# Four-layer mixed kernel: small attentions fed from SBUF, router ahead of the stores, additions and norms by group

## The chip, the cores and the metric

One core of one Trainium2 chip runs the whole program in one launch. The metric is the device time of that launch in microseconds. The engines are TensorE (PE), VectorE (DVE), ScalarE (ACT), GpSimd (POOL) and SyncE (SP), which issues nearly all DMAs.

## What is computed

Four layers act on x, 2 batches of 1024 tokens of width 128, in single precision. Each is

```python
xn = _layernorm(x, axis=-1)
x = x + attn(xn) + ffn(xn)
```

The attention branches differ: layer 1 a gated long convolution with a norm of its own and a residual (so xn is added too), layer 2 attention with 16 heads of width 64, layer 3 attention with 16 heads of width 8, rotary parts and a learned null key, layer 4 attention with 16 heads of width 8. The feed-forward branches of layers 1, 3 and 4 are mixtures of experts with a router, that of layer 2 is quantized to four bits. All attentions are causal.

## The kernel before, in words

`build` (L2026) calls stages one after the other; each opens an SBUF and PSUM scope and one block, whose end is a barrier of all engines. Inside a block each engine has its own in-order program, tied to the others by semaphores. x and xn stay in SBUF by tokens (16 tiles of 128), xnT and y by channels. A group is four tiles, 512 tokens; there are four.

`stage_norm` (L134) works on all 2048 tokens at once: mean, subtraction, square, sum, root on ACT, reciprocal, product, all with `norm_steps` (L111), where `link` makes DVE wait for each of its own steps. Then PE turns the 16 tiles and ACT and DVE copy them to xnT. `stage_add` (L173) turns y back on PE and adds it to x on DVE, in layer 1 after adding xn. `clear_semaphores` (L53) with its barrier stands between a layer's addition and the next norm. `stage_store` (L201) writes x out in one DMA. The convolution stage (L376) uses `norm_steps` by group.

The small attentions (`Heads.small`, layers 3 and 4) keep single precision by splitting q and k into three bf16 parts, high, middle and low, and stacking six copies of 8 rows each on the partitions: 48 rows of q (parts `Q_PARTS`) against 48 of k (`K_PARTS`). Row 96 of q holds the negative maxima, row 96 of k ones, so that the score matmul subtracts the maximum. `stage_project_small` (L998) projects q, k and v, splits them, and SP stores the parts in DRAM in the stacked order (L1043, 24 DMAs) and v (L1047). The same block then holds the router (`route_top2`, L620): its loads come behind the stores in SP's program (L643 to L645), its logits (L654) behind the projections in PE's.

`stage_attend` (L1181 and on) goes over 8 units of four heads (G = 4) of one batch, with two buffers of q, k and v, one for each batch. In each unit PE scores keys against two halves of the queries. Before a unit can be scored, its row maxima must be known: "trials" (L1452) score each block once, DVE reduces it (L1675), PE turns the maxima (L1466), DVE copies them (L1690), and SP moves them into row 96 of q (`put_max`, L1361). Trials of the next unit are woven into PE's program between the scores of this one; the last of a unit's second half fall into the first part of the unit itself. At the first score of each half PE waits for that half's maxima (`max_in`). SP's program for a unit, and what it does at the start:

```python
def unit(i, b, is_last):
    put_max(i, b, 1)
    put_max(*((i + 1, 0) if b else (i, 1)), 0)
    if not is_last:
        sp.wait_ge(scored, NSLOT * (u + 1))
        load_qk(i + 1, b)
        sp.wait_ge(weighed, E_RING + NS * (u + 1))
        load_v(i + 1, b)
```

At the start it issues `load_qk` and `load_v` for both buffers, then the first `put_max`. In the third layer `load_v` has four more DMAs, one for each null row (L1355).

Of the kernel before, what the change touches and what calls it, by code (L numbers as in the profile page):

```python
# [6 lines left out]
F32 = mybir.dt.float32  # L7
# [124 lines left out]


def stage_norm(c, tag):  # L134

    nc = c.nc
    with c.scope() as s:
        scratch = s.sb(f"{tag}_sq", [P, TILES, P])
        stat = s.sb(f"{tag}_stat", [P, 6, TILES])
        tp = [s.ps(f"{tag}_tp{g}", [P, GRP]) for g in range(GROUPS)]  # L140
        step_done, var_ready, root_ready = s.sem(f"{tag}_step"), s.sem(f"{tag}_var"), s.sem(f"{tag}_root")
        xn_ready, turned = s.sem(f"{tag}_xn"), s.sem(f"{tag}_turned")
        block = s.block()

        @block.vector
        def _(dve):
            before_root, after_root = norm_steps(nc, dve, step_done, c.x[:, :, :], c.xn[:, :, :], scratch[:, :, :], stat, [0])
            before_root().then_inc(var_ready, 1)
            dve.wait_ge(root_ready, 1)
            after_root().then_inc(xn_ready, 1)  # L150
            for g in range(1, GROUPS, 2):
                dve.wait_ge(turned, g + 1)
                nc.vector.tensor_copy(c.xnT[:, g * GRP:(g + 1) * GRP], tp[g][:, :])

        @block.scalar
        def _(act):
            act.wait_ge(var_ready, 1)
            nc.scalar.activation(stat[:, 4, :], stat[:, 3, :], ACT.Sqrt).then_inc(root_ready, 1)
            for g in range(0, GROUPS, 2):
                act.wait_ge(turned, g + 1)  # L160
                nc.scalar.activation(c.xnT[:, g * GRP:(g + 1) * GRP], tp[g][:, :], ACT.Copy)

        @block.tensor
        def _(pe):
            pe.wait_ge(xn_ready, 1)
            for t in range(TILES):
                g, k = divmod(t, GRP // P)
                ins = nc.tensor.transpose(tp[g][:, k * P:(k + 1) * P], c.xn[:, t, :], c.ident[:, :])
                if k == GRP // P - 1:
                    ins.then_inc(turned, 1)  # L170


def stage_add(c, tag, also_xn):  # L173

    nc = c.nc
    with c.scope() as s:
        tp = [s.ps(f"{tag}_tp{g}", [P, GRP // P, P]) for g in range(GROUPS)]
        turned, res_added = s.sem(f"{tag}_turned"), s.sem(f"{tag}_res")
        block = s.block()

        @block.tensor
        def _(pe):
            for t in range(TILES):
                g, k = divmod(t, GRP // P)
                ins = nc.tensor.transpose(tp[g][:, k, :], c.y[:, t * P:(t + 1) * P], c.ident[:, :])  # L185
                if k == GRP // P - 1:
                    ins.then_inc(turned, 1)

        @block.vector
# [186 lines left out]
def stage_conv_branch(c, rows):  # L376
# [5 lines left out]
    with c.scope() as s:  # L382
# [1820 lines left out]
```

## Time and profile before

| | |
|---|---|
| median of 3 runs | 2515.43 us (2512.89 to 2517.22) |
| profiled execution | 2514.48 us |
| its span, first to last instruction | 2512.7 us |
| PE busy | 2003.6 us, 80% |
| DVE busy | 1663.0 us, 66% |
| ACT busy | 1205.3 us, 48% |
| GpSimd busy | 850.7 us, 34% |
| mean granted clock | 0.902 of full speed |
| DMA | 157.08 MB, 24.3% of 16 engines' span |

Busy shares are means over stages that have different limits; the timelines by engine tell what each stage waits for. Times in the rows are from the span's start. "SPq" and "PEq" are the queues' own instructions; "+3 forms" means several shapes under one line. A merged row gives the time from the first start to the last end of xN instructions.

### The profile page before, as it was taken

How to read it: one execution, taken by the hardware profiler on the slowest of the kernel's cores; microseconds unless marked ns; L12 is line 12 of the kernel's file. 1: busy time of each engine (PE TensorE's matmuls, PEld its weight loads, DVE VectorE, ACT ScalarE, POOL GpSimd, SP SyncE). 2: the span in 40 equal slices, each digit the busy share in tenths (PEclk: the TensorE clock that was granted, in tenths of full speed). 3: DMA queues.
4: the chain of work that ended last, by engine and by line, in shares of the span. 5: the costliest groups of instructions: out<-in, count | busy, mean ns of one | idle time of the engine just before them, and what ended most of it. 6: DMA issues, size and time to landing. Idle time of an engine off the chain costs nothing. (4 is left out here: it accounts for less than half of the span.)

```text
span 2512.7 us, 39899 instructions
## 1 busy us (share of the span) xinstructions
PE 2003.6 (80%) x11265; PEld 1234.7 (49%) x11265; DVE 1663.0 (66%) x3073; ACT 1205.3 (48%) x2549; POOL 850.7 (34%) x701
## 2 busy tenths in 40 slices
PE   5699997559999999999823344999987359999898
PEld 3267776236666666666511222444435224443676
DVE  6879999435555555555488754676638357775798
ACT  1055554326666666666511120566664216666554
POOL 0357675126666666665600030000004300000475
PEclk9899999769999999999956765899998659999999
DMA  1066663530000000000000034011104421110564
GB/s 37 0 144 144 141 151 82 185 127 29 30 28 19 30 28 30 28 25 24 17 9 1 0 123 112 22 38 27 42 14 88 171 49 34 35 37 22 123 147 105
DMA packets 84323, 157.08 MB, mean 63 GB/s; under 512 B 11856, under 2 KB 49648, under 8 KB 76832
## 3 DMA queue, kind: packets, MB, share of 16 engines
q1 hardware_dynamic: 83536, 155.47, 24.3%
q8 instruction: 34, 0.56, 0.1%
q10 hardware_dynamic: 720, 0.79, 0.1%
q14 instruction: 33, 0.27, 0.0%
HBM read 116.04 MB, written 39.98 MB: 62 GB/s over the span
## 5 line engine op out<-in xcount | busy, mean ns | idle before, releaser
L1603 ACT ACTIVATE a_e_sb<-a_ps 128x512 f32<-128x512 f32 (+3 forms) x1168 | 532.5, 494 | 470.1 <-PE a_ps L1493 245.4
L1675 DVE TENSOR_REDUCE a_neg_max_sb<-a_pm 128x1 f32<-128x512 f32 (+3 forms) x1152 | 574.7, 550 | 125.8 <-PE a_pm L1454 70.4
L1409 POOL TENSOR_TENSOR a_e_lo_sb<-a_e_sb,a_e_hi_sb 128x512 fp32r<-128x512 f32 (+3 forms) x384 | 384.0, 1008 | 274.5 <-ACT a_e_hi_sb L1592 271.7
L1490 PE MATMUL a_ps<-a_q_sb,a_k_sb 97*128 97x512 bf16 (+11 forms) x1536 | 460.1, 346 | 6.1 <-ACT a_e_sb L1603 5.5
L1452 PE MATMUL a_pm<-a_k_sb,a_q_sb 96*128 96x512 bf16 (+7 forms) x1152 | 381.7, 365 | 34.6 <-DMA a_k_sb<-a_k_parts 21.9
L934 POOL TENSOR_TENSOR e_hidden_sb<-e_prod_sb,e_share_sb 128x512 f32<-128x512 f32 x224 | 336.5, 1522 | 159.4 <-DVE e_prod_sb L898 125.8
L1490 PEld LDWEIGHTS a_ps<-a_q_sb,a_k_sb 97*128 97x128 bf16 (+2 forms) x1536 | 204.6, 144 | 165.5 <-ACT a_e_sb L1603 110.7
L907 DVE TENSOR_TENSOR e_hid_lo_sb<-e_hidden_sb,e_hid_hi_sb 128x512 fp32r<-128x512 f32 x224 | 268.2, 1199 | 0.1
L926 POOL MEMSET e_hidden_sb<- 128x1 f32 x3 | 0.3, 102 | 774.1 <-POOLq L73 774.1
L860 ACT ACTIVATE e_silu_sb<-e_pg 128x512 f32<-128x512 f32 x224 | 134.1, 599 | 198.0 <-PE e_pu L790 197.9
L1452 PEld LDWEIGHTS a_pm<-a_k_sb,a_q_sb 96*128 96x128 bf16 (+1 forms) x1152 | 148.8, 132 | 122.6 <-DVE a_neg_max_sb L1675 62.8
L1592 ACT ACTIVATE a_e_hi_sb<-a_e_sb 128x512 fp32r<-128x512 f32 (+3 forms) x384 | 197.8, 515 | 0.0
L1511 PE MATMUL a_po<-a_e_hi_sb,a_vv_sb 128*65 128x512 f32 (+3 forms) x384 | 174.2, 454 | 3.0 <-POOL a_e_lo_sb L1409 2.9
L1454 PE MATMUL a_pm<-a_above_b_sb,a_ident_b_sb 128*128 128x128 bf16 x768 | 176.5, 232 | 0.0
L1493 PE MATMUL a_ps<-a_below_b_sb,a_ident_b_sb 128*128 128x128 bf16 x768 | 171.4, 226 | 0.0
L898 DVE TENSOR_TENSOR e_prod_sb<-e_pu,e_silu_sb 128x512 f32<-128x512 f32 x224 | 153.4, 685 | 26.3 <-ACT e_silu_sb L860 26.3
L1446 PE MATMUL a_pm<-xn_channels,a_w_sb 128*128 128x512 f32 x256 | 134.7, 631 | 42.9 <-DMA a_w_o_sb<-in_a_w_out 42.9
L1519 PE MATMUL a_po<-a_e_sb,a_vv_sb 128*32 128x512 f32 (+3 forms) x1536 | 164.4, 501 | 0.0
L1666 DVE TENSOR_TENSOR a_q_sb<-a_pm,a_q_sb 64x512 fp32r<-64x512 f32 x64 | 43.7, 683 | 181.3 <-ACT a_q_sb L1578 181.3
L870 ACT ACTIVATE e_hid_hi_sb<-e_hidden_sb 128x512 fp32r<-128x512 f32 x224 | 139.7, 624 | 2.9 <-POOL e_hidden_sb L934 2.7
L1511 PE MATMUL a_po<-a_e_lo_sb,a_vv_sb 128*65 128x512 f32 (+3 forms) x384 | 129.2, 337 | 0.0
L1511 PE MATMUL a_po<-a_e_hi_sb,a_vlo_sb 128*65 128x512 f32 (+3 forms) x384 | 129.1, 336 | 0.0
(305 smaller groups left out, 3391.1 us busy)
## 6 DMA issues: line engine op xcount, KB each, us to landing
e_share_sb<-e_shares SPq DMA_DIRECT2D x112, 512.0 KB, 6.3
a_v_rows<-a_v_hi_sb SPq DMA_DIRECT2D x2, 4160.0 KB, 18.7
a_v_low_rows<-a_v_lo_sb SPq DMA_DIRECT2D x2, 4160.0 KB, 27.7
a_vv_sb<-a_v_rows SPq DMA_DIRECT2D x32, 260.0 KB, 2.7
a_vlo_sb<-a_v_low_rows SPq DMA_DIRECT2D x32, 260.0 KB, 2.9
a_v_rows<-a_v_sb SPq DMA_DIRECT2D x2, 4096.0 KB, 12.9
a_vv_sb<-a_v_rows SPq DMA_DIRECT2D x16, 512.0 KB
e_gu_sb<-in_e_w SPq DMA_DIRECT2D x56, 128.0 KB, 5.5
```

The source lines that it names most:

```text
L907: nc.vector.tensor_tensor(h_lo[par][:, columns(g)], hidden[:, g, :], h_hi[par][:, columns(g)].bitcast(F32), ALU.subtract).then_inc(hidden_ ...
L934: nc.gpsimd.tensor_tensor(hidden[:, g, :], prod[g % 2][:, :], share[par][:, columns(g)], ALU.mult).then_inc(hidden_done, 1)
L1409: nc.gpsimd.tensor_tensor(e_lo[n % E_RING][:, lo:], e[n % E_RING][:, 0, lo:], e_hi[n % E_RING][:, lo:].bitcast(F32), ALU.subtract).then_in ...
L1452: ins = nc.tensor.matmul(bank[:, 0:hi - lo], lhs, k[b][0:lead, 0, g, lo:hi], start=True, stop=not diag)
L1454: ins = nc.tensor.matmul(bank[:, t * P - lo:hi - lo], ident_b[:, :], above_b[:, :], start=False, stop=True)
L1490: ins = nc.tensor.matmul(bank[:, lo - first:], k[b][0:terms[m], m, g, t * P:(t + 1) * P], q[b][0:terms[m], m, half, g, lo - first:], start ...
L1493: ins = nc.tensor.matmul(bank[:, lo - first:lo - first + P], ident_b[:, :], below_b[:, :], start=False, stop=True)
L1511: ins = nc.tensor.matmul(po[half][0:h.out_rows, lo:], lhs[b][:, 0, t, :], rhs[st % E_RING][:, lo:], start=st in (0, H0) and lhs is v and r ...
L1519: ins = nc.tensor.matmul(po[half][g * h.out_rows:(g + 1) * h.out_rows, lo:], lhs, e[st % E_RING][:, 0 if t == NULL else g, lo:], start=st ...
L1592: nc.scalar.activation(e_hi[n % E_RING][:, lo:], e[n % E_RING][:, 0, lo:], ACT.Copy).then_inc(e_rounded, 1)
L1603: nc.scalar.activation(e[st % E_RING][:, g, lo:], ps[n % RING][:, lo:], ACT.Exp, scale=scale).then_inc(exp_done, 1)
L1675: nc.vector.tensor_reduce(out=dst, in_=bank[:, 0:hi], op=ALU.max, axis=AX.X, negate=True).then_inc(trial_read, 1)
```

## The change

Four things are done. The norm works by group with the statistics operations of DVE (`bn_stats`, `bn_aggr`), and the addition of y stands in the same stage, ahead of each group's norm; in layer 1 GpSimd adds xn. The output is stored by group. The router's loads stand behind the projection's loads. The bf16 parts and v of the small attentions stay in SBUF; the stores are gone, and each unit's operands are put together by SP from those tiles, 8 partitions at a time, in a loop written out rather than one of registers.

```diff
-def norm_steps(nc, dve, step_done, src, dst, scratch, stat, count):
+def norm_steps(nc, dve, step_done, src, dst, work, tiles, count):
     def before_root():
-        link(nc.vector.tensor_reduce(out=stat[:, 0, :], in_=src, op=ALU.add, axis=AX.X))
-        link(nc.vector.tensor_scalar(stat[:, 1, :], stat[:, 0, :], 1.0 / P, None, ALU.mult))
-        link(nc.vector.tensor_tensor(dst, src, over_last(stat[:, 1, :], P), ALU.subtract))
-        link(nc.vector.tensor_tensor(scratch, dst, dst, ALU.mult))
-        link(nc.vector.tensor_reduce(out=stat[:, 2, :], in_=scratch, op=ALU.add, axis=AX.X))
-        return nc.vector.tensor_scalar(stat[:, 3, :], stat[:, 2, :], 1.0 / P, EPS, ALU.mult, ALU.add)
+        for t in here:
+            ins = nc.vector.bn_stats(work.stats[:, t, :], src[:, t, :])
+        link(ins)
+        for t in here:
+            ins = nc.vector.bn_aggr(work.both[:, t, :], work.stats[:, t, :])
+        link(ins)
+        return nc.vector.tensor_scalar(work.var[:, tiles], work.both[:, tiles, 1], EPS, None, ALU.add)
     def after_root():
-        link(nc.vector.reciprocal(stat[:, 5, :], stat[:, 4, :]))
-        return nc.vector.tensor_tensor(dst, dst, over_last(stat[:, 5, :], P), ALU.mult)
+        link(nc.vector.reciprocal(work.inverse[:, tiles], work.root[:, tiles]))
+        for t in here:
+            ins = nc.vector.tensor_scalar(dst[:, t, :], src[:, t, :], work.both[:, t, 0:1], work.inverse[:, t:t + 1], ALU.subtract, ALU.mult)
+        return ins
...
+def stage_norm(c, tag, add_y, also_xn):
...
+        if also_xn:
+            @block.gpsimd
+            def _(pool):
+                for g in range(GROUPS):
+                    nc.gpsimd.tensor_tensor(c.x[:, group(g), :], c.x[:, group(g), :], c.xn[:, group(g), :], ALU.add).then_inc(xn_added, 1)
...
+            def before(g):
+                if also_xn:
+                    dve.wait_ge(xn_added, g + 1)
+                if add_y:
+                    dve.wait_ge(y_turned, g + 1)
+                    count[0] += 1
+                    nc.vector.tensor_tensor(c.x[:, group(g), :], ty[g][:, :, :], c.x[:, group(g), :], ALU.add).then_inc(step_done, 1)
+                    dve.wait_ge(step_done, count[0])
+                halves[g][0]().then_inc(var_ready, 1)
...
+            before(0)
+            for g in range(GROUPS):
+                if g + 1 < GROUPS:
+                    before(g + 1)
+                after(g)
...
 def stage_store(c):
...
+            for g in range(GROUPS):
+                sp.wait_ge(added, g + 1)
+                here = slice(g * PER, (g + 1) * PER)
+                sp.dma_start(out[:, here, :], c.x[:, here, :]).then_inc(stored, 16)
...
 stage_project_small:
+            load_route(sp)
-                                dst = rows[:, k * h.width:(k + 1) * h.width, b, :]
-                                sp.dma_start(dst, part[name][p][:, b, :]).then_inc(stored, 16)
...
-            sp.dma_start(h.v, v[:, :, :, :]).then_inc(stored, 16)
-            sp.wait_ge(stored, n + 16)
...
 stage_attend:
             def load_qk(i, b):
                 for g in range(G):
-                    head = bass.ds(i * G + g, 1)
-                    sp.dma_start(q[b][0:h.rows, 0, :, g, :], h.q[head, :, b, :].rearrange("g r (x n) -> (g r) x n", x=2)).then_inc(qk_in[b][g], 16)
-                    sp.dma_start(k[b][0:h.rows, 0, g, 0:h.keys], h.k[head, :, b, :].rearrange("g r n -> (g r) n")).then_inc(qk_in[b][g], 16)
+                    head = slice((i * G + g) * W, (i * G + g + 1) * W)
+                    for n in range(6):
+                        here = slice(n * W, (n + 1) * W)
+                        sp.dma_start(q[b][here, 0, :, g, :], h.part["q"][Q_PARTS[n]][head, b, :].rearrange("r (x n) -> r x n", x=2)).then_inc(qk_in[b][g], 16)
+                        sp.dma_start(k[b][here, 0, g, 0:h.keys], h.part["k"][K_PARTS[n]][head, b, :]).then_inc(qk_in[b][g], 16)
...
-            with sp.Fori(0, last) as i:
-                for b in range(2):
-                    unit(i, b, False)
+            if h.small:
+                for i in range(last):
+                    for b in range(2):
+                        unit(i, b, False)
...
-        QK_LOADS, V_LOADS = 32, 16 * (1 + G * h.null if h.small else 2)
+        QK_LOADS, V_LOADS = 192, 16 * (1 + G * h.null if h.small else 2)
...
 build:
         experts(0, rows)
-        stage_add(c, "s0", also_xn=True)
         c.clear_semaphores()
-        stage_norm(c, "n1")
+        stage_norm(c, "n1", add_y=True, also_xn=True)
```

Below is how instructions stand in the two programs (tile names as in the code, then the shape; waits in brackets by semaphore, whose names are those of its first use). First SP in the projection and router stage of the third layer, before:

```order
L1043 DMA a_k_parts<-a_k_part_sb 16x8x1025 x3
L1043 DMA a_k_parts<-a_k_part_sb 16x8x1025 [waits cv_zeroed]
L1043 DMA a_k_parts<-a_k_part_sb 16x8x1025
L1047 DMA a_v_rows<-a_v_sb 128x8192 [waits r0_rows,r0_turned]
L641 UNCONDITIONAL_BRANCH [waits cv_step]
L643 DMA r_w_sb<-in_r_w 128x8
L644 DMA r_bias_sb<-in_r_b 128x8
L645 DMA r_lower_sb<-in_lower 128x64
L235 DMA e_shares<-r_shares_sb 8x512 [waits cv_proj_d]
```

And in the changed kernel:

```order
L1084 DMA a_sin_sb<-in_sin 128x1024
L1087 DMA a_k_full_sb<-in_a_k_null 128x1 x2
L686 DMA r_w_sb<-in_r_w 128x8
L687 DMA r_bias_sb<-in_r_b 128x8
L688 DMA r_lower_sb<-in_lower 128x64
L691 UNCONDITIONAL_BRANCH
L281 DMA e_shares<-r_shares_sb 8x512 [waits cv_spec_r]
L281 DMA e_shares<-r_shares_sb 8x512 x3
L283 DMA e_shares<-in_ones 16x256
```

The loads of the router's weights moved from behind 24 stores and the store of v to directly behind the null keys' loads; the stores are gone.

SP in a steady unit of the third layer's attention, before, from a unit's two maxima on (ISA rows compute addresses):

```order
L1359 REGISTER_ALU
L1361 DMA a_q_sb<-a_max_rows_sb 1x16x128 [waits e0_prod_done]
L1359 ISA
L1361 DMA a_q_sb<-a_max_rows_sb 1x16x128 [waits e0_prod_done]
L1375 ISA
L1343 ISA [waits e0_w_rounded]
L1343 DMA a_q_sb<-a_q_parts 48x2x512
L1344 ISA
L1344 DMA a_k_sb<-a_k_parts 48x1025
```

And now, the end of one unit's loads, its v and null loads, the two maxima, and the next unit's first loads:

```order
L1385 DMA a_q_sb<-a_q_part_sb 8x2x512
L1386 DMA a_k_sb<-a_k_part_sb 8x1025
L1393 DMA a_vv_sb<-a_v_sb 128x4x256 [waits e0_w_split]
L1399 DMA a_vn_sb<-in_a_v_null 1x32 x4
L1405 DMA a_q_sb<-a_max_rows_sb 1x16x128 [waits e0_silu_done] x2
L1385 DMA a_q_sb<-a_q_part_sb 8x2x512 [waits e0_x_split]
L1386 DMA a_k_sb<-a_k_part_sb 8x1025
```

The order of loads and maxima is kept; between the wait for the scores and the v load there were 8 DMAs of 48 partitions, and are 48 of 8 partitions.

DVE in the first norm, before:

```order
L120 TENSOR_REDUCE n_stat_sb<-x_tokens 128x16
L121 TENSOR_SCALAR n_stat_sb<-n_stat_sb 128x16 [waits n0_step]
L122 TENSOR_TENSOR xn_tokens<-x_tokens,n_stat_sb 128x2048 [waits n0_step]
L123 TENSOR_TENSOR n_sq_sb<-xn_tokens 128x2048 [waits n0_step]
L124 TENSOR_REDUCE n_stat_sb<-n_sq_sb 128x16 [waits n0_step]
L125 TENSOR_SCALAR n_stat_sb<-n_stat_sb 128x16 [waits n0_step]
L128 RECIPROCAL n_stat_sb<-n_stat_sb 128x16 [waits n0_root]
L129 TENSOR_TENSOR xn_tokens<-xn_tokens,n_stat_sb 128x2048 [waits n0_step]
```

And now, the first two groups' statistics and the first group's product:

```order
L132 BN_STATS n_stats_sb<-x_tokens 128x6 x4
L135 BN_AGGR n_both_sb<-n_stats_sb 128x2 [waits n0_step]
L135 BN_AGGR n_both_sb<-n_stats_sb 128x2 x3
L137 TENSOR_SCALAR n_var_sb<-n_both_sb 128x4 [waits n0_step]
L132 BN_STATS n_stats_sb<-x_tokens 128x6 x4
L135 BN_AGGR n_both_sb<-n_stats_sb 128x2 [waits n0_step]
L135 BN_AGGR n_both_sb<-n_stats_sb 128x2 x3
L137 TENSOR_SCALAR n_var_sb<-n_both_sb 128x4 [waits n0_step]
L140 RECIPROCAL n_inverse_sb<-n_root_sb 128x4 [waits n0_root]
L142 TENSOR_SCALAR xn_tokens<-x_tokens,n_both_sb,n_inverse_sb 128x128 [waits n0_step]
```

Eight instructions over all tiles became some fourteen for each group, and the next group's statistics stand ahead of this group's product.

## Rows read from the trace of the kernel before

**Rows 1.** Windows: us; busy (count) of PE, PEld, DVE, ACT, POOL; clock; DMA share; GB/s.

```profile
1653.00:1665.80 12.80, 11.70 (x126) 5.95 (x122) 8.39 (x21) 7.35 (x18) 0.00 (x0) 1.00 0.40 105
1665.80:1689.50 23.70, 23.47 (x200) 10.24 (x196) 17.31 (x37) 15.88 (x34) 0.00 (x0) 1.00 0.01 2
2129.30:2141.10 11.80, 10.80 (x103) 5.33 (x101) 8.72 (x21) 6.94 (x18) 0.00 (x0) 1.00 0.40 116
```

**Rows 2.** Timeline of SP, third layer's attention: start us, us, queue, line, operation.

```profile
1652.57 0.34 SPq L1343 DMA_DIRECT2D a_q_sb<-a_q_parts  x1
...
1658.26 1.27 SPq L1355 DMA_DIRECT2D a_vn_sb<-in_a_v_null  x4
1660.78 14.22 SPq L1361 DMA_DIRECT2D a_q_sb<-a_max_rows_sb  x2
```

**Rows 3.** Timelines of PE and SP: second half of a unit, loads of the fourth layer.

```profile
1665.82 0.40 PE L1484 MATMUL a_ps<-a_q_sb,a_k_sb 97*32 97x512 bf16 x4
...
2129.29 0.34 SPq L1343 DMA_DIRECT2D a_q_sb<-a_q_parts  x1
...
2141.14 0.39 PE L1490 MATMUL a_ps<-a_q_sb,a_k_sb 97*128 97x512 bf16 x1
```

**Rows 4.** Timelines of SP, DVE and PE: start of the third layer's attention.

```profile
1547.55 0.35 SPq L1337 DMA_DIRECT2D a_above_sb<-in_mask_above  x1
...
1560.36 0.17 DVE L1680 SCALAR_TENSOR_TENSOR a_neg_max_sb<-a_pm,a_neg_max_sb 128x16 f32<-128x16 f32 x1
...
1578.48 0.62 PE L1484 MATMUL a_ps<-a_q_sb,a_k_sb 97*32 97x512 bf16 x4
```

**Rows 5.** Lines by source: duration ns min/median/max; last row: landing of L1361.

```profile
L1355 SPq DMA_DIRECT2D a_vn_sb<-in_a_v_null x32: 228/234/366, 1552.7 to 1805.7; - x32
...
L235 SPq DMA_DIRECT2D e_shares<-r_shares_sb x20: 283/295/309, 1543.8 to 2030.5; - x20
...
L1343 SPq DMA_DIRECT2D a_q_sb<-a_q_parts x64: 316/329/1389, 1548.4 to 2266.3; - x64
...
L1361 SPq DMA_DIRECT2D a_q_sb<-a_max_rows_sb x96: 502/590/802, 538.6 to 2303.4; - x96
...
DMA to landing us min/median/max: 1.6/1.6/3.5
```

**Rows 6.** Timeline of SP: the sixteen stores of router rows.

```profile
2025.46 5.38 SPq L235 DMA_DIRECT2D e_shares<-r_shares_sb  x16
```

**Rows 7.** Timeline of PE: v projections and router logits, third and fourth layer.

```profile
1498.43 2.93 PE L1069 MATMUL a_pv<-a_wv_sb,xn_channels 128*128 128x128 f32 x12
1522.95 6.99 PE L654 MATMUL r_pl<-r_w_sb,xn_channels 128*128 128x8 f32 x32 [21.59 <-DMA r_lower_sb<-in_lower]
...
1976.41 5.05 PE L1069 MATMUL a_pv<-a_wv_sb,xn_channels 128*128 128x128 f32 x24 [6.40 <-ACT a_v_sb L1111]
...
2004.60 7.00 PE L654 MATMUL r_pl<-r_w_sb,xn_channels 128*128 128x8 f32 x32 [23.15 <-DMA r_lower_sb<-in_lower]
```

**Rows 8.** Windows: the first norm; addition and norm of layers 1 and 3.

```profile
7.84:25.09 17.25, 3.67 (x16) 3.27 (x16) 13.43 (x10) 2.65 (x4) 0.00 (x0) 1.00 0.00 0
428.18:451.33 23.15, 7.07 (x32) 6.44 (x32) 18.20 (x15) 2.69 (x4) 0.00 (x0) 0.57 0.00 0
1933.86:1956.78 22.92, 7.32 (x32) 6.51 (x32) 16.20 (x14) 2.69 (x4) 0.00 (x0) 0.50 0.00 1
```

**Rows 9.** Timeline of DVE: two casts of 128x128, one addition of a group.

```profile
1550.99 0.23 DVE L1626 CAST a_above_b_sb<-a_above_sb 128x128 bf16<-128x128 f32 x1 [7.18 <-DMA a_below_sb<-in_mask_below]
1551.13 0.22 DVE L1627 CAST a_below_b_sb<-a_below_sb 128x128 bf16<-128x128 f32 x1
...
1934.98 0.69 DVE L197 TENSOR_TENSOR x_tokens<-s_tp,x_tokens 128x512 f32<-128x512 f32 x1 [1.43 <-PE s_tp L185]
```

**Rows 10.** Windows: an idle stretch of PE and what follows it.

```profile
1484.60:1493.80 9.20, 0.62 (x6) 0.42 (x4) 9.03 (x8) 5.96 (x5) 0.00 (x0) 0.76 0.36 113
1493.80:1497.40 3.60, 3.60 (x13) 2.90 (x13) 2.23 (x2) 1.53 (x7) 0.00 (x0) 0.50 0.94 294
```

More of the change, by code:

```diff
@@ L145, in _ @@
         @block.vector
         def _(dve):
[L147 to L153, printed above, removed]
+            count = [0]
@@ new lines, in _ @@
+            halves = [norm_steps(nc, dve, step_done, c.x, c.xn, work, group(g), count) for g in range(GROUPS)]
+            def before(g):
[7 more added lines that the diff above has]
+                halves[g][0]().then_inc(var_ready, 1)
@@ L155, in _, with after, place @@
+            def after(g):
+                dve.wait_ge(root_ready, g + 1)
+                halves[g][1]().then_inc(xn_ready, 1)
+            before(0)
[3 more added lines that the diff above has]
+                after(g)
         @block.scalar
         def _(act):
-            act.wait_ge(var_ready, 1)
-            nc.scalar.activation(stat[:, 4, :], stat[:, 3, :], ACT.Sqrt).then_inc(root_ready, 1)
-            for g in range(0, GROUPS, 2):
+            def place(g):
@@ L160, in _ @@
                 act.wait_ge(turned, g + 1)
-                nc.scalar.activation(c.xnT[:, g * GRP:(g + 1) * GRP], tp[g][:, :], ACT.Copy)
+                nc.scalar.activation(c.xnT[:, g * GRP:(g + 1) * GRP], tx[g][:, :], ACT.Copy)
+            for g in range(GROUPS):
+                act.wait_ge(var_ready, g + 1)
+                nc.scalar.activation(work.root[:, group(g)], work.var[:, group(g)], ACT.Sqrt).then_inc(root_ready, 1)
+                if g >= 2:
+                    place(g - 2)
+            for g in range(GROUPS - 2, GROUPS):
+                place(g)
@@ L645, in _ @@
         sp.dma_start(lower[:, :, :], c.dram["lower"].to_broadcast([P, E, E])).then_inc(loaded, 16)
-        sp.wait_ge(rows_ready, GROUPS)
-        parts = [(slice(g * GRP, (g + 1) * GRP), shares[32 * g:32 * g + E, :]) for g in range(GROUPS)]
-        store_rows(sp, c, rows, parts, E, copies, 2 * copies if copies == 1 else copies, stored)
-    @block.tensor
-    def _(pe):
-        pe.wait_ge(loaded, 48)
-        for t in range(TILES):
-            ins = nc.tensor.matmul(pl[:, t, :], c.xnT[:, t * P:(t + 1) * P], w[:, :], start=True, stop=True)
-        ins.then_inc(logits_ready, 1)
-        pe.wait_ge(share_ready, 1)
-        for t in range(TILES):
-            g, k = divmod(t, GRP // P)
-            ins = nc.tensor.matmul(pt[32 * g:32 * g + E, k * P:(k + 1) * P], share[:, t, :], c.ident[:, :], start=True, stop=True)
-            if k == GRP // P - 1:
-                ins.then_inc(turned, 1)
@@ L1009, in stage_project_small @@
         rest = {n: s.sb(f"{tag}_{n}_rest", list(full[n].shape)) for n in "qk"}
-        part = {n: [s.sb(f"{tag}_{n}_part{i}", list(full[n].shape), BF16) for i in range(3)] for n in "qk"}
-        v = s.sb(f"{tag}_v", [P, HEADS, TILES, h.out_rows])
+        part, v = h.part, h.v_all
         pq = [s.ps(f"{tag}_pq{i}", [P, GRP]) for i in range(2)]
@@ L1388, in _ @@
                 put_max(0, 0, half)
-            with sp.Fori(0, last) as i:
-                for b in range(2):
-                    unit(i, b, False)
+            if h.small:
+                for i in range(last):
+                    for b in range(2):
+                        unit(i, b, False)
+            else:
+                with sp.Fori(0, last) as i:
+                    for b in range(2):
+                        unit(i, b, False)
             for b in range(2):
                 unit(last, b, True)
-        QK_LOADS, V_LOADS = 32, 16 * (1 + G * h.null if h.small else 2)
+        QK_LOADS, V_LOADS = 192, 16 * (1 + G * h.null if h.small else 2)
         @block.gpsimd
```

222 lines of the change are left out of this document (117 added, 105 removed).

## The prediction, made before the changed kernel was run

> **What bounds the kernel now.** The kernel is one long chain of stages with a barrier between each two, so no single engine's share tells what an edit is worth. I read the busy time by stretches first. In a steady unit of the third layer's attention (a unit is four heads of one batch) TensorE works 11.70 of 12.80 us in the first half and 23.47 of 23.70 in the second, at full clock; DVE has 8.39 and 17.31 [rows 1]. A unit is thus bound by TensorE, whose in-order program mixes scores, weighted sums and the next units' trial maxima. Anything that makes TensorE wait there is paid in full. Then I read SP's timeline [rows 2]: right after the last score of a unit (1652.57) it issues eight q and k loads, a v load and four null rows, up to 1659.53, and only then, at 1660.78, the row of maxima for the second half of the unit that TensorE is already scoring. TensorE starts that second half at 1665.82; in the fourth layer's attention loads start at 2129.29 and the second half at 2141.14 [rows 3]. So the maxima have 13.25 us (third layer) and 11.85 us (fourth) from the first load to their use. Today there is slack; the change fills just this stretch. Last, the timelines of the router's stage and the norms [rows 7, 8].
>
> **The change part by part.** The profiled execution took 2514.5 us, span 2512.7; the median of the three runs is 2515.4, 0.9 more. The sum is made against 2514.5. No change means within 0.2%, 5 us, about what a measurement can tell.
>
> *Router ahead of the stores, stores gone.* SP stored the parts and then v, and only then loaded the router's weights. TensorE ended its v projections at 1498.43+2.93 = 1501.36 and began the router's logits at 1522.95; in the fourth layer 1981.46 and 2004.60 [rows 7]. Now the three loads stand behind the projection weights, 20 us early, and the logits follow directly: minus 21.6 and minus 23.1. DVE and ACT have nothing left by then that lasts longer. The 32 logit matmul halves took 6.99 us each layer after an idle TensorE; following work directly, part runs at 2.4 GHz: minus 2 each (0 to 3.5). Sum **minus 49** (45 to 52).
>
> *Addition and norm fused.* Three of the four places where a norm stands, from the second on with the addition ahead of it, lasted 17.25, 23.15 and 22.92 us, DVE busy 13.4 to 18.2 [rows 8]; the third layer's is like the last. Now a group of four tiles takes four statistics, four aggregations, four tensor_scalar of 128x128, and small linked steps. No row shows the first two. Nearest: casts of 128x128 follow each other by 0.14 us, an operation of 128x128 alone lasts 0.23 [rows 9]. I take 0.19, 0.12 (an input of six columns) and 0.20, between the two, and 0.42 for the linked steps: 2.5 us a group (2.1 to 3.5 with 0.14 or 0.26 for all twelve), plus 0.69+0.04 for the addition [rows 9]. Four groups: 10 us without addition, 12.9 with. Behind the last group stand four transposes and a copy, 2 us; ahead of the first, the semaphore clearing, which only moves, and four transposes of y, some 2 us. So 12.2 for 17.25, and about 17.6 for the others: minus 5, 5.5 and 5.2, and for the third layer's, whose transposes may run at the faster clock already, minus 4. GpSimd's addition of xn in layer 1 leads DVE by a group and hides. In the convolution DVE drops below TensorE's own work (taps, logits): minus 1.3. The output leaves in four pieces, the last a quarter of the bytes: I estimate minus 2. Sum **minus 23** (8 to 31).
>
> *Operands put together out of SBUF.* A unit's q and k now come in 48 DMAs of 8 partitions where 8 DMAs of 48 rows did. What counts is how fast SP issues. Bounds: the cheapest DMA here, one row of 128 bytes, lasts 0.234 us; the only SBUF to SBUF copies, the maxima, 0.502 at least, 0.590 in the median [rows 5]. The nearest in partitions, row length and direction of the source is the store of router rows, 8x512 single: 0.295 each, and sixteen in a row 5.38 us, a pitch of 0.34 [rows 5, 6]. The q loads have one dimension more, as those of L1343, whose shortest is 0.316. I take **0.345**, and keep 0.27 and 0.54 (duration plus the 0.04 gap) for the cases below. 48 x 0.345 = 16.6 us. The third layer adds v and four null rows, 1.5 us; the fourth v, 0.43. The maxima land 1.6 us after issue [rows 5]. They arrive at 16.6+1.5+0.1+1.6 = 19.8 and 18.7 us, so TensorE waits 6.6 and 6.9 us. Nothing gives this back: ACT and DVE live off TensorE's program, in which the next trials stand behind the waiting score; the new loads themselves are all in before it resumes. After a stretch of 9.2 us in which TensorE worked only 0.62, the granted clock was 0.50, that is 1.2 GHz, for the next 3.6 us [rows 10]. At most half of that time is lost, 1.8 us; TensorE also waits for others then, so I take 1.2 us a wait (0 to 1.8). The loads follow six of eight units: 6 x 7.8 + 6 x 8.1 = **plus 95**.
>
> *Start of each attention.* SP loads both buffers before the first maxima. The first unit's trials run on DVE: those of half 0 ended 12.8 us after SP's start (1560.36 against 1547.55) and the first score came after 30.9 [rows 4]. Now the fourth head's operands are issued by 0.9+16.6, land some 2.5 later, and its four trials and the null step take 2.4: 22.4, so plus 9.6. The maxima row, behind 96 loads, is issued at 37 and lands by 39 to 41, level with that. Fourth layer alike: **plus 19** together. The v loads out of SBUF, and the loop written out on SP, I cost at nothing: the v load is waited for a unit later, and SP stood waiting most of each unit, 14.22 us lying between two maxima alone [rows 2].
>
> Here a rule speaks the other way. The Trainium skill, "DMA: Bandwidth & Descriptors", section "Issuing engines are not separate DMA queues", calls the sequencer's time to start DMAs "usually small relative to the DMA itself". By it the 95 and 19 would be near nothing; the rows, 0.34 us of issue sixteen times over, speak against it where many small DMAs precede an urgent one.
>
> Sum: 2514.5 - 49 - 23 + 95 + 19 = **2557**.
>
> **The rivals.**
> Slow issue: copies from SBUF to SBUF cost what the only such rows show, 0.502+0.04. For it: same memories on both sides. Against: those have 16 partitions gathered into one, these keep their shape. 48 x 0.54 = 25.9; waits of 15.9 and 16.2, with the clock 17.1 and 17.4, six each: 207; starts 26 each: 52; 2514.5 - 72 + 259 = 2701.
> Cheap issue, the faster side: 8 partitions cost hardly more than one, 0.27 a DMA. Then 13.0 us, waits of 3.0 and 3.3, no clock lost, 38; starts 12; 2514.5 - 72 + 50 = 2493. It decides from a pitch of 0.29 down. Against: sixteen equal pieces at 0.34.
> No wait at all, where issue is free: 2514.5 - 72 = 2443. For it: SP has idle time in every unit. Against: that time lies behind the urgent maxima, not ahead of them [rows 2]. The rule cited above belongs here.
> The fusion saves nothing, if the short DVE operations cost 0.3 each: 2557 + 23 = 2580. That is the part that would not do what it says; rows 9 make it unlikely.
>
> **How the numbers follow.** The forecast, with pitches of 0.31 to 0.42, holds 2510 to 2607 (0.31 without clock loss and the best norm, 0.42 gives waits of 10.1): chance 0.64, of which 0.03 ends within 0.2%. Slow issue 0.17, no gain in the norm 0.04, cheap issue 0.10, none waited for 0.05. Of cheap issue 0.02 ends within 0.2%, where some clock is lost. So same is 0.03+0.02 = 0.05, faster 0.08+0.05 = 0.13, slower 0.61+0.17+0.04 = 0.82. The range 2508 to 2690 leaves out both fast rivals and the far end of slow issue, under 0.2.
>
> **What would show it.** In the profile after: SP's q and k copies 0.34 us apart, and 16 to 17 us of them at the start of each unit; TensorE waiting for the DMA of the maxima at the second half's first score, 6 to 7 us, in six units of each attention; units some 8 us longer than 12.80+23.70 = 36.5 us in the third layer [rows 1]; router logits directly behind the v projections; norms of 12 and 17.6 us. Units unchanged would refute the main term, and a pitch of 0.5 or more the size.

## The result

The changed kernel takes 2877.26 us, median of 4 runs (2871.84 to 2878.93), against 2516.32 (2512.89 to 2521.43) before: ratio 1.1429, 95% interval 1.1403 to 1.1454. It is slower, as forecast, but by 361 us, where the forecast had 42 and its range ended at 2690.

The profiled execution took 2878.5 us, with a span of 2876.7 and a mean clock of 0.848 (0.902 before). TensorE is busy for 2042.2 us, 39 more than before, and 71% of the span: the new time is waiting.

SP's timeline of one steady unit of the third layer's attention, whose loads begin at 1883.60 (start us, us, queue, line, operation):

```profile
1883.60 0.77 SPq L1385 DMA_DIRECT2D a_q_sb<-a_q_part_sb  x1
1884.41 0.69 SPq L1386 DMA_DIRECT2D a_k_sb<-a_k_part_sb  x1
...
1918.28 0.67 SPq L1386 DMA_DIRECT2D a_k_sb<-a_k_part_sb  x1
1918.99 0.69 SPq L1393 DMA_DIRECT2D a_vv_sb<-a_v_sb  x1
1919.72 1.58 SPq L1399 DMA_DIRECT2D a_vn_sb<-in_a_v_null  x4
1921.35 0.57 SPq L1405 DMA_DIRECT2D a_q_sb<-a_max_rows_sb  x1
```

The same copies by source line (duration in ns, min/median/max):

```profile
L1385 SPq DMA_DIRECT2D a_q_sb<-a_q_part_sb x384: 712/720/1269, 1508.2 to 2636.2; - x192
```
```profile
L1386 SPq DMA_DIRECT2D a_k_sb<-a_k_part_sb x384: 655/667/792, 1509.0 to 2637.0; - x192
```

TensorE's timeline in that unit, with the idle time before each row and what ended it:

```profile
1902.78 0.28 PE L1501 MATMUL a_pm<-a_k_sb,a_q_sb 96*128 96x128 bf16 x1 [6.39 <-DMA a_k_sb<-a_k_part_sb]
...
1923.14 0.62 PE L1533 MATMUL a_ps<-a_q_sb,a_k_sb 97*32 97x512 bf16 x4 [17.78 <-DMA a_q_sb<-a_max_rows_sb]
```

And windows of it: the wait, and two stretches behind it (us; busy of PE, PEld, DVE, ACT, POOL; clock):

```profile
1896.00:1923.00 27.00, 2.97 (x22) 1.39 (x20) 1.96 (x4) 1.11 (x4) 0.00 (x0) 0.59 0.17 40
1923.00:1928.00 5.00, 4.86 (x26) 1.91 (x26) 1.96 (x4) 2.58 (x5) 0.00 (x0) 0.50 0.00 0
1928.00:1932.00 4.00, 4.00 (x46) 2.22 (x48) 2.70 (x7) 2.84 (x6) 0.00 (x0) 1.00 0.00 0
```

The 48 copies take 35.3 us, a pitch (from one start to the next) of 0.735 us, where 0.345 was forecast. The row of maxima is issued 37.75 us after the unit's first load, where it was 8.2 before [rows 2], and the second half starts at 39.54, where it was 13.25 [rows 3]. TensorE is idle for 24 us of this unit, 6.39 ahead of the second head's operands and 17.78 ahead of the maxima, and comes out at the half clock. Units last 65.6 us in the third layer and 62.6 in the fourth (means of the last five intervals between v loads), where 36.8 and 33.5 stood.

The router did what was forecast. TensorE's timeline of the third layer, to set beside [rows 7]:

```profile
1474.81 8.18 PE L1109 MATMUL a_pv<-a_wv_sb,xn_channels 128*128 128x128 f32 x28 [8.58 <-ACT a_v_sb L1151]
1482.79 6.83 PE L701 MATMUL r_pl<-r_w_sb,xn_channels 128*128 128x8 f32 x32
```

So did the norm. DVE's timeline of one group of the first norm, to set beside [rows 8, 9]:

```profile
12.08 0.86 DVE L132 BATCH_NORM_STATS2 n_stats_sb<-x_tokens 128x6 f32<-128x128 f32 x4
12.98 0.38 DVE L135 BATCH_NORM_AGGREGATE n_both_sb<-n_stats_sb 128x2 f32<-128x6 f32 x4
13.39 0.17 DVE L137 TENSOR_SCALAR n_var_sb<-n_both_sb 128x4 f32<-128x4 f32 x1
13.47 0.17 DVE L140 RECIPROCAL n_inverse_sb<-n_root_sb 128x4 f32<-128x4 f32 x1
13.68 1.11 DVE L142 TENSOR_SCALAR xn_tokens<-x_tokens,n_both_sb,n_inverse_sb 128x128 f32<-128x128 f32 x4
```

The next group's statistics begin at 14.71, so a group takes 2.63 us (2.5 forecast).

Where the 364.0 us between the two profiled executions lie (us, stage by stage from the two timelines):

| | change | forecast |
|---|---|---|
| four norms with additions | -4.6, -5.5, -3.9, -5.2 | -5, -5.5, -4, -5.2 |
| convolution; output | -5.6; -2.9 | -1.3; -2 |
| routers of layers 3 and 4 | -21.0, -26.2 | -23.6, -25.1 |
| attentions of layers 3 and 4 | +216.1, +220.8 | +56.4, +58.2 |
| experts of layer 3 | +2.1 | 0 |

All but the attentions together gave 73 us, where 72 were forecast. Nearly the whole error stands in one row, that of the attentions.

### The profile page after: what moved, and what is told of

It reads as the page before. It is cut to its first block and busy times, and to the rows that moved or that the text cites. A ratio compares the mean times of both kernels' runs of the same rounds, so it can differ in the third digit from the quotient of the medians.

```text
span 2876.7 us, 40385 instructions
## 1 busy us (share of the span) xinstructions
PE 2042.2 (71%) x11262; PEld 1241.9 (43%) x11265; DVE 1647.7 (57%) x3280; ACT 1217.2 (42%) x2569; POOL 855.3 (30%) x705
## 5 line engine op out<-in xcount | busy, mean ns | idle before, releaser
L1652 ACT ACTIVATE a_e_sb<-a_ps 128x512 f32<-128x512 f32 (+3 forms) x1168 | 538.6, 493 | 855.8 <-PE a_ps L1542 341.1
L1724 DVE TENSOR_REDUCE a_neg_max_sb<-a_pm 128x1 f32<-128x512 f32 (+3 forms) x1152 | 580.6, 551 | 558.6 <-PE a_pm L1503 503.9
L1539 PE MATMUL a_ps<-a_q_sb,a_k_sb 97*128 97x512 bf16 (+11 forms) x1536 | 475.1, 356 | 132.3 <-DMA a_q_sb<-a_max_rows_sb 126.5
L1501 PE MATMUL a_pm<-a_k_sb,a_q_sb 96*128 96x512 bf16 (+7 forms) x1152 | 396.8, 379 | 178.8 <-DMA a_k_sb<-a_k_part_sb 168.2
L1503 PE MATMUL a_pm<-a_above_b_sb,a_ident_b_sb 128*128 128x128 bf16 x768 | 186.4, 243 | 0.0
L1568 PE MATMUL a_po<-a_e_sb,a_vv_sb 128*32 128x512 f32 (+3 forms) x1536 | 172.3, 524 | 0.0
## 6 DMA issues: line engine op xcount, KB each, us to landing
a_v_low_rows<-a_v_lo_sb SPq DMA_DIRECT2D x2, 4160.0 KB, 28.1
```

Source lines behind the costliest of these rows:

```text
L1501: ins = nc.tensor.matmul(bank[:, 0:hi - lo], lhs, k[b][0:lead, 0, g, lo:hi], start=True, stop=not diag)
L1503: ins = nc.tensor.matmul(bank[:, t * P - lo:hi - lo], ident_b[:, :], above_b[:, :], start=False, stop=True)
L1539: ins = nc.tensor.matmul(bank[:, lo - first:], k[b][0:terms[m], m, g, t * P:(t + 1) * P], q[b][0:terms[m], m, half, g, lo - first:], start ...
L1568: ins = nc.tensor.matmul(po[half][g * h.out_rows:(g + 1) * h.out_rows, lo:], lhs, e[st % E_RING][:, 0 if t == NULL else g, lo:], start=st ...
L1652: nc.scalar.activation(e[st % E_RING][:, g, lo:], ps[n % RING][:, lo:], ACT.Exp, scale=scale).then_inc(exp_done, 1)
L1724: nc.vector.tensor_reduce(out=dst, in_=bank[:, 0:hi], op=ALU.max, axis=AX.X, negate=True).then_inc(trial_read, 1)
```

## The experiments

**The norms alone.** The router's loads are put behind the stores again, and q, k and v go through DRAM in the old shapes:

```diff
-                    for n in range(6):
-                        sp.dma_start(q[b][here, 0, :, g, :], h.part["q"][Q_PARTS[n]][head, b, :]...)
-                        sp.dma_start(k[b][here, 0, g, 0:h.keys], h.part["k"][K_PARTS[n]][head, b, :])
+                    sp.dma_start(q[b][0:h.rows, 0, :, g, :], h.q[head, :, b, :]...)
+                    sp.dma_start(k[b][0:h.rows, 0, g, 0:h.keys], h.k[head, :, b, :]...)
```


> Only the norms, the additions and the store by group; the router's loads stand behind the stores again, q, k and v go through DRAM and come in 48-row DMAs. Theory: what the six places gained in the profile of the changed kernel is this part's own (4.6 + 5.5 + 3.9 + 5.2 in the four norms, 5.6 in the convolution, 2.9 in the store, 27.7 us together), so the time is 2516 - 28 = 2488 us. Rival (my sum before the run, 23 us, is right and the convolution's 4 us more came from something else in the change): 2493. Rival (the norms gain nothing by themselves): 2516.

Measured: 2484.25 us (2481.11 to 2487.30), ratio 0.9876 (0.9857 to 0.9896), 29.7 us under the 2513.94 of the kernel before beside it. The norms, the additions and the store earn by themselves what their stages showed.

**The router's loads first as well**, with the stores behind them:

```diff
+            load_route(sp)
             n = 0
             for i, (name, parts, rows) in enumerate((("q", Q_PARTS, h.q), ("k", K_PARTS, h.k))):
...
-            load_route(sp)
```


> As the run before, but the router's loads stand ahead of the stores, which stay. Theory: what hid the gain in the changed kernel is the operands alone, and the two routers give 21.0 and 26.2 us with or without the stores, since SP is through with them before the shares are ready: 2488 - 47 = 2441 us, 3% under the kernel before. Rival (the stores must go for the router to gain, because SP still stands in them when the shares are ready): the attentions start as late as before, 2480 or more.

Measured: 2438.99 us (2436.80 to 2443.68), ratio 0.9695 (0.9679 to 0.9712), 3% under the kernel before and 45.3 under the last run, where the routers of the changed kernel gave 47.2. The stores never had to go: nearly all that they cost was their place ahead of three small loads. This is the fastest kernel of the study.

**Eight rows at a time, but from DRAM**, in the changed kernel's number and order:

```diff
-                        sp.dma_start(q[b][here, 0, :, g, :], h.part["q"][Q_PARTS[n]][head, b, :]...)
-                        sp.dma_start(k[b][here, 0, g, 0:h.keys], h.part["k"][K_PARTS[n]][head, b, :])
+                        sp.dma_start(q[b][here, 0, :, g, :], h.q[head, here, b, :]...)
+                        sp.dma_start(k[b][here, 0, g, 0:h.keys], h.k[head, here, b, :])
```


> As the run before, but a unit's q and k come from DRAM in 48 DMAs of 8 rows, in the changed kernel's order and number. Theory A (the pitch of 0.735 us is the price of a copy from SBUF to SBUF): issue falls to about 0.34, the waits are those of my forecast, 6.6 and 6.9 us a unit: 2441 + 95 + 19 = 2555 us (2535 to 2590). Theory B (it is the price of a DMA of eight rows or of many in a row, wherever the data lie): pitch 0.7 and about 2870 us. Either way TensorE waits in the second halves for the maxima.

Measured: 2585.43 us (2576.24 to 2589.77), ratio 1.0281 (1.0260 to 1.0302). SP's timeline, and the row of TensorE that waited:

```profile
1671.36 0.28 SPq L1403 DMA_DIRECT2D a_q_sb<-a_q_parts  x1
1671.69 0.30 SPq L1404 DMA_DIRECT2D a_k_sb<-a_k_parts  x1
...
1687.33 0.30 SPq L1404 DMA_DIRECT2D a_k_sb<-a_k_parts  x1
1687.67 0.38 SPq L1411 DMA_DIRECT2D a_vv_sb<-a_v_rows  x1
```
```profile
1692.02 0.62 PE L1551 MATMUL a_ps<-a_q_sb,a_k_sb 97*32 97x512 bf16 x4 [7.06 <-DMA a_q_sb<-a_max_rows_sb]
```

Forty-eight copies now take 16.3 us, a pitch of 0.34, and the wait is 7.06 us (6.6 forecast); in the fourth layer such a wait is 8.08 (6.9). The first score comes 40.3 us after SP's start, 9.6 more than in the run before, as forecast. With one end in DRAM the forecast's picture comes true; the number of copies and their eight rows do not make the pitch of 0.735. What the picture lacks is behind the wait (windows of this run: the wait, then two stretches after it):

```profile
1684.50:1691.20 6.70, 0.46 (x8) 0.00 (x0) 0.48 (x1) 0.00 (x0) 0.00 (x0) 0.84 0.38 108
1691.20:1695.00 3.80, 2.98 (x19) 1.09 (x20) 0.98 (x2) 1.15 (x2) 0.00 (x0) 0.50 0.00 0
1695.00:1700.00 5.00, 5.00 (x25) 1.91 (x23) 1.87 (x4) 2.32 (x5) 0.00 (x0) 0.57 0.00 0
```

The clock stays near 0.5 for some 8 us after the wait, where the forecast took the 3.6 us of [rows 10]. Those ended where the window was cut; the next one in the kernel before is still slow:

```profile
1497.40:1500.00 2.60, 2.60 (x10) 2.02 (x10) 0.00 (x0) 1.36 (x5) 0.00 (x0) 0.58 0.99 332
```

This unit lasts 47.1 us, 10.3 longer than 36.8, so 3.2 of them lie behind the wait. On the mean units are 9.6 us longer in the third layer and 10.5 in the fourth, where 7.8 and 8.1 were forecast: 25 us together. The expectation was short by 30 us against the median and by 21 against this profiled execution, the shortest of the four (2576.24).

**The price of a copy by itself.** A stage of its own ahead of the output, eight DMAs of each shape, each group waited for:

```diff
+            for i in range(8):
+                sp.dma_start(D[0:8, i, 0:1025], S[64:72, i, 0:1025]).then_inc(sem, 16)
+            sp.wait_ge(sem, 144)
...
```


> The kernel before with a stage of its own ahead of the output, in which SP issues 14 groups of eight DMAs, each group of one shape, ACT then one group and GpSimd one; the stage writes nothing that the output uses. Theory A (SBUF at both ends is what costs): the SBUF to SBUF groups of 8 rows last 0.6 to 0.75 us, the groups of 8 rows from or to DRAM 0.25 to 0.35. Theory B (the shape costs): all groups of 8x1025 last 0.6 to 0.75, those of 48 rows 0.33. Theory C (length of a row costs): 8x128 lasts 0.3 or less where 8x1025 lasts 0.67. The same group from ACT should last as from SP.

By source line (ns, min/median/max): SBUF to SBUF 8x1025; 8x2x512 as q's; one row of 128 elements; 128x1024; then from DRAM 8x1025 and 48x1025, to DRAM 8x1025 and 48x1025; last, GpSimd, 8x1025 SBUF to SBUF:

```profile
L2106 SPq DMA_DIRECT2D pr_dst_sb<-pr_src_sb x8: 624/624/758, 2526.4 to 2531.3; - x8
```
```profile
L2115 SPq DMA_DIRECT2D pr_q_sb<-pr_src_sb x8: 685/686/767, 2546.6 to 2551.8; - x8
```
```profile
L2121 SPq DMA_DIRECT2D pr_dst_sb<-pr_src_sb x8: 562/589/591, 2560.3 to 2564.7; - x8
```
```profile
L2130 SPq DMA_DIRECT2D pr_dst_sb<-pr_src_sb x8: 471/601/669, 2579.5 to 2584.1; - x8
```
```profile
L2133 SPq DMA_DIRECT2D pr_dst_sb<-pr_dr x8: 287/295/312, 2587.4 to 2589.8; - x8
```
```profile
L2139 SPq DMA_DIRECT2D pr_dst_sb<-pr_dr x8: 323/422/423, 2595.4 to 2598.6; - x8
```
```profile
L2142 SPq DMA_DIRECT2D pr_dw<-pr_src_sb x8: 269/295/297, 2602.8 to 2605.1; - x8
```
```profile
L2145 SPq DMA_DIRECT2D pr_dw<-pr_src_sb x8: 307/427/579, 2606.6 to 2609.9; - x8
```
```profile
L2159 POOL DMA_DIRECT2D pr_dst_sb<-pr_src_sb x8: 518/518/702, 2620.5 to 2624.3; - x8
```

A row of 256 bytes and a tile of 256 KB cost SP the same 0.6 us where both ends lie in SBUF, and 8x1025 costs 0.295 where one end is DRAM. With one end in DRAM 48 rows cost 0.42, so rows count there, where within SBUF 48 rows cost 0.592; even so each such copy is below every copy within SBUF in the median. Theory A stands; within SBUF q's extra dimension adds 0.06 and row length nothing (8x128 took 0.624 too). ACT, alone, took 0.631 for 8x1025.

A second stage of this kind asked what the two ends and two issuers do:

```diff
+            for i in range(8):
+                sp.dma_start(dw[0:8, i, 0:1025], dr[0:8, i, 0:1025]).then_inc(sem, 16)
...
+            act.wait_ge(sem, 272)
+            for i in range(8):
+                act.dma_start(D[16:24, i, 0:1025], S[64:72, i, 0:1025]).then_inc(act_sem, 16)
```


> A second stage of single shapes ahead of the output, which the output doesn't use: eight DMAs each of DRAM to DRAM 8x1025, of SBUF to SBUF 8x512 single precision, then SP and ACT eight copies of 8x1025 at the same time, then SP and GpSimd at the same time. Theory A (SBUF at both ends costs the issuer 0.62, whatever the type, and each issuer has its own time): DRAM to DRAM 0.3 or less, single precision 0.62, and both engines together still 0.62 and 0.63 each. Theory B (what costs is a part that the issuers share): with two at a time each copy lasts 1.2.

DRAM to DRAM; then SP and ACT at the same time:

```profile
L2108 SPq DMA_DIRECT2D pr_dw<-pr_dr x8: 585/586/717, 2527.8 to 2532.4; - x8
```
```profile
L2114 SPq DMA_DIRECT2D pr_dst_sb<-pr_src_sb x8: 624/625/702, 2540.9 to 2545.7; - x8
```
```profile
L2126 ACTq DMA_DIRECT2D pr_dst_sb<-pr_src_sb x8: 648/712/1473, 2540.9 to 2546.8; - x8
```

Theory A was wrong in one half: DRAM to DRAM costs 0.586 too, so it is two ends of the same kind that cost, not SBUF. It was right in the other: two issuers hardly slow each other (0.625 and 0.712, where each alone takes 0.624 and 0.631, not 1.2). SP beside GpSimd took 0.624 and 0.518, as alone, and single precision 8x512 within SBUF 0.625.

**The order of SP's program.** The changed kernel, with the second half's maxima after the 16th of the 48 copies:

```diff
                         sp.dma_start(k[b][here, 0, g, 0:h.keys], h.part["k"][K_PARTS[n]][head, b, :])...
+                        if middle and (g, n) == (1, 1):
+                            put_max(*middle, 1)
```


> The changed kernel, with the row of maxima for a unit's second half issued after 16 of the 48 copies, ahead of the other 32. Theory (two costs: the maxima stand behind 35 us of issue, and SP itself needs 48 x 0.735 + 3.5 = 38.8 us a unit): TensorE no longer waits some 18 us in the second half for the maxima, but the last head's copies land only 37 us after the unit's start, so its trials and the next unit's first maxima come at 41 to 43: units of 42 to 46 us where there were 65 and 62.5, 2600 to 2650 us. Rival (the late loads themselves are the wait, and the maxima only happen to come last): units stay near 60 and the time above 2800. Rival (the order was all): units of 37, 2520.

Measured: 2808.72 us (2808.12 to 2809.39), ratio 1.1181 (1.1162 to 1.1199): 69 us under the changed kernel where 230 to 280 were expected. The expectation was wrong; the rival on record, in which the late loads themselves are the wait (units near 60 us, above 2800), was right, and TensorE's timeline says how:

```profile
1644.77 0.29 PE L1503 MATMUL a_pm<-a_k_sb,a_q_sb 96*128 96x128 bf16 x1 [7.01 <-DMA a_k_sb<-a_k_part_sb]
1653.61 0.28 PE L1503 MATMUL a_pm<-a_k_sb,a_q_sb 96*128 96x128 bf16 x1 [4.05 <-DMA a_k_sb<-a_k_part_sb]
1662.44 0.23 PE L1503 MATMUL a_pm<-a_k_sb,a_q_sb 96*128 96x128 bf16 x1 [2.54 <-DMA a_k_sb<-a_k_part_sb]
```

Nothing in this unit waits for the maxima any more; TensorE waits for the k operands of one head after the other. The loads of this unit began at 1624.97. The first trial of the next unit's fourth head runs at 1662.44, 37.5 us later. In the kernel before, the same trial stands here, in the units whose loads begin at 1652.57 and, in the fourth layer, at 2129.29:

```profile
1670.63 0.22 PE L1452 MATMUL a_pm<-a_k_sb,a_q_sb 96*128 96x128 bf16 x1
...
2144.44 0.22 PE L1452 MATMUL a_pm<-a_k_sb,a_q_sb 96*128 96x128 bf16 x1
```

That is after 18.1 and 15.2 us. TensorE's program is in order: what stands behind that trial waits with it, and the unit grows by 19.4 us and 1.4 more, to 57.6. So a unit has **two gates**: its maxima (13.25 us after its start, 11.85 in the fourth layer) and the fourth head's operands (18.1 and 15.2). Each head has such a gate; in a steady unit of the third layer before, those of the second and third stand at 11.6 and 14.5, and with evenly spaced copies the fourth is the most late. What counts for the length of a unit is the gate that comes latest against its need, not the sum. In the changed kernel the maxima came 26.3 us late and the fourth head's operands would have been some 19, by estimate (the last issued at 35.3, a landing of 1.6); moving the maxima away uncovers the second gate.

**The same order with DRAM operands**, maxima after the 32nd of the 48:

```diff
                         sp.dma_start(k[b][here, 0, g, 0:h.keys], h.k[head, here, b, :])...
+                        if middle and (g, n) == (2, 3):
+                            put_max(*middle, 1)
```


> The run with 48 DMAs of 8 rows from DRAM, with the second half's maxima issued after 32 of the 48. Theory (its 12 units are 10.3 us longer than before by the wait of 7.06 us and some 3.2 us at the half clock behind it, and by nothing else): the maxima are issued 10.9 us after the unit's start, land at 12.6, and the units are as long as before: 2585 - 124 = 2461 us (2455 to 2480), of which some 20 are the two starts. Rival (48 DMAs cost something beyond their place in the queue, by memory or engines that they keep busy): above 2500.

Measured: 2498.43 us (2498.02 to 2501.28), ratio 0.9948 (0.9932 to 0.9965), above the 2455 to 2480 expected. Units of the third layer are 0.6 us longer than in the fastest kernel, as expected, those of the fourth 5.4: 48 copies and the maxima take 17 us of issue. The fourth head's first trial comes 18.4 us after the unit's start in one unit and 19.0 in the next, with that layer's second gate at 15.2; TensorE waits some 2 us for its operands there, and up to 1.2 for the maxima. 6 x 0.6 + 6 x 5.4 and two starts of 10 and 8 make 54 of the 59 us above the fastest kernel.

**Another issuer.** The changed kernel, the 48 copies issued by GpSimd:

```diff
+            if h.small:
+                for b in range(2):
+                    load_qk(pool, 0, b)
+                for i in range(last):
+                    for b in range(2):
+                        pool.wait_ge(scored, NSLOT * (2 * i + b + 1))
+                        load_qk(pool, i + 1, b)
```


> The changed kernel, with the 48 copies of a unit issued by GpSimd, which has nothing else to do in these stages; SP keeps v, the null rows and the maxima. Theory (a copy costs its issuer, not the DMA engines; GpSimd's pitch was 0.53 us): a unit's copies are issued in 25.6 us beside everything, the last lands 27.4 us after the start, before its trials, units as before, and only the two starts are longer, by some 17 us each: 2439 + 35 = 2474 (2460 to 2510). Rival (GpSimd is slower here than when it issued alone, beside DVE at work, or the copies themselves are slow): pitch above 0.75, units above 42 us, 2600 or more.

Measured: 2626.05 us (2621.44 to 2629.85), ratio 1.0452 (1.0431 to 1.0472), 251 under the changed kernel. GpSimd's timeline of a unit:

```profile
1636.31 0.59 POOL L1380 DMA_DIRECT2D a_q_sb<-a_q_part_sb  x1 [20.33 <-PE a_ps L1544]
1636.90 0.53 POOL L1381 DMA_DIRECT2D a_k_sb<-a_k_part_sb  x1
...
1661.88 0.59 POOL L1380 DMA_DIRECT2D a_q_sb<-a_q_part_sb  x1
1662.47 0.53 POOL L1381 DMA_DIRECT2D a_k_sb<-a_k_part_sb  x1
```

And TensorE's at the first trial of the fourth head:

```profile
1664.42 0.23 PE L1503 MATMUL a_pm<-a_k_sb,a_q_sb 96*128 96x128 bf16 x1 [1.02 <-DMA a_k_sb<-a_k_part_sb]
```

The expectation, 2474, was wrong by 152 us. The pitch was 0.556, near the 0.53 expected, so the rival of a slow GpSimd is out; but the last copy is needed long before the 27.4 us at which it was expected, the same mistake as above. That trial runs 28.1 us after the unit's start against a gate at 18.1: 10.0 late, and units of the third layer are 47.0, 10.2 longer. In the fourth the gate is at 15.2 and units are 48.6, 15.1 longer. With the two starts, some 19 us each, that is 189 us for the 187 above the fastest kernel. I wrote both expectations before I had read the second gate.

**Two issuers**, to test the two gates with a number: k from SP with the maxima after the 16th of 24, q from GpSimd:

```diff
+                    if h.small:
+                        sp.wait_ge(scored, NSLOT * (u + 1))
+                        load_k(sp, i + 1, b, lambda: put_max(*((i + 1, 0) if b else (i, 1)), 1))
...
+                        pool.wait_ge(scored, NSLOT * (2 * i + b + 1))
+                        load_q(pool, i + 1, b)
```


> The changed kernel with its copies from SBUF, the 24 of k issued by SP with the second half's maxima after the 16th, the 24 of q by GpSimd. Theory (two gates, of which only the later one counts: the second half of a unit needs its maxima 13.25 us after the unit's start in the third layer and 11.85 in the fourth; the trials of the next unit's last head need its operands at 18.0 and 15.2; behind a wait comes a third of it again at the half clock): the maxima land at 13.6, the last copy is issued at 17.6 and lands at 19.4, so a unit waits 1.4 us in the third layer and 4.2 in the fourth, 2 and 5.5 with the clock, where the changed kernel had 28.5 and 29: 6 x 2 + 6 x 5.5 = 45, the starts 10 each: 2439 + 65 = 2504 us (2485 to 2525). Rival (SBUF copies cost more than their place in the queues, in the DMA engines or at SBUF's side, or GpSimd and SP hinder each other): 2560 or more. Rival (the starts decide, 20 us and more each): 2530.

Measured: 2491.01 us (2487.51 to 2491.63), ratio 0.9905 (0.9881 to 0.9929); 2504 was expected, within 2485 to 2525. Units of the third layer are 37.1, 0.3 longer (2 expected), of the fourth 37.9, 4.4 longer (5.5). The same 48 copies a unit that put the changed kernel 361 us behind leave it 1% ahead once each issuer is through with its share early: in the third layer SP issues its 24 and the row of maxima within 16.7 us, GpSimd its 24 within 13.3. It doesn't beat the fastest kernel, whose operands come from DRAM in 8 copies a unit: units and starts are longer here, and the stores that it saves were hidden.

## Why the prediction was wrong

- *What bounds, and where the wait would be*: right. TensorE waits at the second half's first score for the maxima, which stand behind the copies on SP, in six units of each attention. Undoing that part alone gives 2438.99, and the forecast without its operands term was 2443.
- *Router*: right, 47.2 for 49. The logits behind working matmuls took 6.83 us for 6.99 in the third layer and 4.18 for 7.00 in the fourth, where 2 each was forecast.
- *Norm*: right for the four norms; the convolution gave 5.6, not 1.3, since 3.4 of it up to the input projections (17.84 us from the stage's start before, 14.48 after), the other 2.2 later in the stage, which I did not follow. The sum by stages is 27.7 for 23.
- *The step that failed* is "The nearest in partitions, row length and direction of the source is the store of router rows ... I take **0.345**". I chose the nearest row by shape. The nearest by memories was in the same group, the maxima from SBUF to SBUF, 0.590 in the median [rows 5], and the first probe shows that 8x1025 costs SP 0.624 within SBUF and 0.295 with one end in DRAM. The real pitch was 0.735. Put into the forecast's own formula it gives 35.3+1.5+0.1+1.6 = 38.5 and a wait of 25.2 us in the third layer, where 26.3 (39.54 - 13.25) was measured. Of the rest 0.9 is v and the null rows: v out of SBUF, which I "cost at nothing", lasts 0.69 where it lasted 0.39, and the five take 2.36 us (1918.99 to 1921.35) for the 1.5 forecast.
- *The rival "slow issue"* had the right row and a wrong price from it: it took the shortest of those copies, 0.502, as if it were their cost, where their median is 0.590 and q's form costs 0.720. Its "against" (sixteen partitions gathered into one) named a difference that shows no price: those copies lasted 0.590, and in the probe one row to one row 0.589. So even the range ended too low: an upper bound has to come from the median of the dearest row at least, with something added for a dimension more.
- *Clock*: 1.2 us a wait was too little, since the 3.6 us of slow clock in [rows 10] were the length of the window and not of the slow stretch. After a wait of 7 us it was 3.2, and 2.5 behind the longer ones of the changed kernel (65.6 - 36.8 = 28.8, less 26.3).
- *Starts*: 9.6 us each was forecast; in the third layer the first score now comes at 1585.91 for a start at 1507.28, 78.6 us, where it was 30.9 [rows 4] (30.7 in the fastest kernel). The 96 copies ahead of the first maxima take 70 us. I had called the maxima "level" with the operands; with the real pitch they are far behind.
- *The rule on issuing*, that the sequencer's time is "usually small relative to the DMA itself" (the Trainium skill, "DMA: Bandwidth & Descriptors", section "Issuing engines are not separate DMA queues"), would have made the operands nearly free, my rival of 2443. The trace disagrees: 48 copies take SP 35.3 us where the row of maxima lands 1.6 us after its issue, and handing them to another engine, so that SP's maxima no longer stand behind them, gave 251 us back.
- *In sum*: 6 x 28.8 + 6 x 29.1 = 347 for the units where 95 was forecast, and 90 for the starts where 19 was.

## What to carry to other kernels

In these runs a DMA cost its issuer mainly by the memories at its two ends (0.23 to 0.43 us with one end in DRAM, 0.59 to 0.72 with both ends of one kind, medians), hardly by its bytes: keeping data in SBUF to save a round trip through DRAM can double the issue time of each copy, and replacing 8 copies by 48 multiplies it. Before such an edit, list for each waiting point of the in-order consumer when it needs its data after the issuer starts (here 13.25 and 18.1 us), and compare each with the issue time ahead of it; only the gate that is missed by most shows, and the next one can be right behind it. And ask first whether what is removed was waited for at all: moving three small loads ahead of the stores gave 45.3 us of the 47.2 that came with removing them.

## What the runs showed of the hardware

- SP's time for a DMA with both ends in SBUF was 0.59 to 0.69 us in the probe from 256 bytes to 256 KB, DRAM to DRAM 0.586; between the two it was 0.295 for eight rows and 0.42 to 0.43 for 48 (medians). In the changed kernel the copies lasted some 0.04 longer than alone (0.720 and 0.667 for 0.686 and 0.624). Why two ends of one kind cost double, no run tells.
- GpSimd issued such copies faster than SP, 0.518 for 0.624. The Trainium skill, "DMA: Bandwidth & Descriptors", section "SWDGE vs HWDGE vs iDMA", gives the hardware path that SP uses the "faster setup". For the issuer's time per copy within SBUF the measurement says otherwise, and it decides; from issue to landing GpSimd's copies took 1.8 and 2.0 us in the two probes, and SP's rows of maxima 1.6.
- After a wait of 7 us the granted clock stood at 0.50 to 0.57 for 8.8 us, and behind the two waits of the changed kernel, 24 us together, at 0.50 for 5 us.
